# A layer kernel's opening: x loaded and normalised by pairs of tiles, on more queues and engines

## The edit

x comes in four transfers of two tiles instead of two of four. Wk, Wq and the biases are issued from ScalarE's queue, behind its warm-up activation, instead of SyncE's. Statistics go by pairs of tiles; tiles 0 and 1 are scaled apart from tiles 2 and 3, and ScalarE normalises tile 0, GpSimd tile 1, VectorE tiles 2 and 3. TensorE transposes each tile of x after a wait for that tile alone. The first two products take their six terms in another order and wait for each operand where it is first used. Both first parts of `kq0` and `kq1` are made ahead of the middle parts, and one of the middle parts (`kq1`'s) is sent from ScalarE's queue. The ones rows and Wo are issued behind the first products' parts. The plan has six matmuls fewer that keep TensorE busy (twelve instead of eighteen ahead of `kq0`), and `wq0` stands ahead of `x0`.

```diff
...
     PLAN = """
-        w10 wk0 w4 x0 x1 wq0 w4 kq0 kq1 w8 wr0 wv0 x3 at1 x2 bt1 kq2 kq3 v2 lt0 4mx lg0 2mx bo v0 mx router kq4.0 mx
+        w8 wk0 w2 wq0 w2 x0 x1 kq0 kq1 w8 wr0 wv0 x3 at1 x2 bt1 kq2 kq3 v2 lt0 4mx lg0 2mx bo v0 mx router kq4.0 mx
         choice kq4.1 kq4 mx wo0 mx v1 mx kq5.0 mx kq5.1 2mx kq5 2mx v3 2mx at0 m mx bt0 3mx h0.0 2mx h0.1 2mx h0 2mx st
         ht0 2mx st mx st mx h1.0 mx h1.1 h1 st pv 2mx st m 2mx 2st h2.0 2mx h2.1 h2 2mx pv ht1 st mx st 2mx y0.0 y0.1
         2mx y0.2 y0 mx pv ht2 2mx st mx h3.0 mx h3.1 2mx h3 st 2mx pv kq6.0 kq6.1 2mx kq6 2mx st mx kq7.0 2mx kq7.1 mx
...
     fills = [k[0] for w, k in pe_jobs if w == "fill"]
     opening = [f for f in fills if f[0] not in ("h", "ht", "y") and not (f[0] == "kq" and f[1] >= EARLY)]
+    scaled = [(0, 2), (2, HB), (HB, T)]
     SPLIT = ("wk", "wq", "wv", "x", "at")
     reader = {"wk": "dve", "wq": "dve", "x": "dve", "kq": "kq", "wr": "act", "lt": "act", "lg": "dve", "wv": "dve",
               "at": "dve", "v": "dve", "bt": "act", "wo": "act", "h": "dve", "ht": "act", "y": "dve"}
...
-    dve_jobs = [("stats", (0,)), ("norm_x", (0,))]
+    dve_jobs = [("stats", (0,)), ("stats", (1,)), ("scale_x", (0,)), ("scale_x", (1,)), ("norm_x", ())]
     pool_jobs = []
     dma_jobs = []
-    dma_jobs += [("part", (i, n)) for n in range(3) for i in (0, 1)]
+    BY_ACT = (1, 1)
+    dma_jobs += [("part", (i, n)) for n in range(3) for i in (0, 1) if (i, n) != BY_ACT] + [("ones", 0)]
     for w, k in pe_jobs:
         if w == "fill":
...
                 dve_jobs.append(("rest", (i,)))
                 if i in LOW_BY_POOL:
                     pool_jobs.append(("low", i))
-                else:
-                    dve_jobs.append(("low_part", (i,)))
+                elif i == 1:
+                    dve_jobs += [("low_part", (0,)), ("low_part", (1,))]
                 if i == 3:
                     dma_jobs += [("part", (i, n)) for n in range(3) for i in (2, 3)]
             elif what == "kq":
...
                 dve_jobs.append(("low", (k[0],)))
                 if k[0] == ("wk", 0):
                     dve_jobs.append(("bias", ()))
-                elif k[0] == ("wq", 0):
-                    dve_jobs += [("stats", (1,))]
+                elif k[0] == ("x", 1):
+                    dve_jobs += [("stats", (2,)), ("stats", (3,))]
             elif what == "lg":
                 dve_jobs.append(("lg", ()))
             elif what in ("v", "h", "y"):
...
             dma_jobs.append(("m", k[0]))
     at = dve_jobs.index(("rest", (0,)))
-    dve_jobs[at + 1:at + 1] = [("scale_x", (1,))]
-
-    act_jobs = [("std", 0)]
+    dve_jobs[at + 1:at + 1] = [("scale_x", (2,))]
+
+    act_jobs = [("std", 0), ("std", 1), ("norm_x", 0)]
     for w, k in pe_jobs:
         if w == "fill":
             if k[0] in split_fills:
...
                 if i < EARLY:
                     act_jobs.append(("high_part", i))
                     if i == 0:
-                        act_jobs.append(("std", 1))
-                    act_jobs.append(("middle", i))
+                        act_jobs.append(("std", 2))
+                    elif i == 1:
+                        act_jobs += [("middle", 0), ("middle", 1), ("part", BY_ACT)]
+                    else:
+                        act_jobs.append(("middle", i))
                 else:
                     act_jobs.append(("late_parts", i))
             elif reader[k[0][0]] == "act":
...
             return [x[:].rearrange("p c n -> p (c n)") for x in w_T[what]]
-        l_x = [sem(f"l_x{j}") for j in range(2)]
+        l_x = [sem(f"l_x{q}") for q in range(T // 2)]
         l_w = {n: sem(f"l_{n}") for n in ("wk", "wq", "wv", "wo", "a", "b", "wr")}
         l_bkq = sem("l_bkq")
         l_bv = sem("l_bv")
...
         s_xn1 = sem("s_xn1")
+        s_xn_act = sem("s_xn_act")
+        s_xn_pool = sem("s_xn_pool")
...
         @block.sync
         def _(sp):
-            sp.dma_start(x_sb[:, 0:HB, :], xin[:, 0:HB, :]).then_inc(l_x[0], 16)
-            sp.dma_start(x_sb[:, HB:T, :], xin[:, HB:T, :]).then_inc(l_x[1], 16)
-            for n, w in (("wk", Wk), ("wq", Wq)):
-                sp.dma_start(w_raw[n], w.rearrange("(a p) c -> p a c", p=P)).then_inc(l_w[n], 16)
-            for a in range(C):
-                for to, b in ((bias_k, bk), (bias_q, bq)):
-                    sp.dma_start(to[:, a:a + 1], b[a * P:(a + 1) * P].rearrange("(h d) -> d h", d=DH),
-                                 allow_slow_non_contiguous=True).then_inc(l_bkq, 16)
+            for q in range(T // 2):
+                sp.dma_start(x_sb[:, 2 * q:2 * q + 2, :], xin[:, 2 * q:2 * q + 2, :]).then_inc(l_x[q], 16)
             sp.dma_start(wr_raw, Wr).then_inc(l_w["wr"], 16)
             sp.dma_start(br_all[:], br.partition_broadcast(P)).then_inc(l_br, 16)
             sp.dma_start(w_raw["wv"], Wv.rearrange("(a p) c -> p a c", p=P)).then_inc(l_w["wv"], 16)
...
             for a in range(C):
                 sp.dma_start(b_raw[:, a], B[:, a * P:(a + 1) * P, :].rearrange("e p r -> p e r"))\
                   .then_inc(l_w["b"], 16)
-            sp.wait_ge(s_ones, 1)
-            sp.dma_start(stack["k"][KR:MR, :, :], ones_row[:].unsqueeze(1).broadcast_to([MR - KR, H, S]))\
-              .then_inc(s_kone, 16)
-            sp.dma_start(w_raw["wo"], Wo.rearrange("(a p) c -> p a c", p=P)).then_inc(l_w["wo"], 16)
-
             def to_stack(k):
                 i, n = k
                 w, c, j = kq_items[i]
...
                         sp.dma_start(stack[w][s:KR:PARTS, c * 8:c * 8 + 8, j * HALF:(j + 1) * HALF],
                                      parts[:, i % NPT, n, :]).then_inc(s_stack[i][n], 16)
+            def ones_and_wo(_):
+                sp.wait_ge(s_ones, 1)
+                sp.dma_start(stack["k"][KR:MR, :, :], ones_row[:].unsqueeze(1).broadcast_to([MR - KR, H, S]))\
+                  .then_inc(s_kone, 16)
+                sp.dma_start(w_raw["wo"], Wo.rearrange("(a p) c -> p a c", p=P)).then_inc(l_w["wo"], 16)
+
             def maximum_rows(u):
                 g, j = units[u]
                 sp.wait_ge(m_row, u + 1)
...
                              mrow[:, u % 2, :]).then_inc(m_there[u], 16)
             for what, i in dma_jobs:
-                {"part": to_stack, "m": maximum_rows}[what](i)
+                {"part": to_stack, "ones": ones_and_wo, "m": maximum_rows}[what](i)
             for k in range(2 * NQ):
                 q, j, c, t = share_of(k)
                 if any(quarters[n][1] == j for n in range(q + 1, NQ)):
...
                 last = nc.gpsimd.memset(prio[:, e:e + 1], float(E - e))
             last.then_inc(s_prio, 1)
+            pool.wait_ge(s_norm, 1)
+            nc.gpsimd.tensor_scalar(xn_sb[:, 1, :], x_sb[:, 1, :], rstd[:, 1:2], nmr[:, 1:2], ALU.mult, ALU.add)\
+              .then_inc(s_xn_pool, 1)
             nc.gpsimd.memset(v_aug[:, :, :, DH:VW], 0.0).then_inc(s_vone, 1)
             pool.wait_ge(s_vone, 1)
             nc.gpsimd.memset(v_aug[:, :, :, DH:DH + 1], 1.0).then_inc(s_vone, 1)
-            pool.wait_ge(s_norm, 2)
+            pool.wait_ge(s_norm, 3)
             for t in range(HB, T):
                 nc.gpsimd.tensor_scalar(xn_sb[:, t, :], x_sb[:, t, :], rstd[:, t:t + 1], nmr[:, t:t + 1],
                                         ALU.mult, ALU.add).then_inc(s_xn1, 1)
             pool.wait_ge(s_xn1, HB)
-            pool.wait_ge(s_xn, HB)
+            pool.wait_ge(s_xn_pool, 1)
+            pool.wait_ge(s_xn_act, 1)
+            pool.wait_ge(s_xn, 2)
             def hide(s):
                 pool.wait_ge(exp_done, 2 * s + 2)
...
         def _(act):
             act.wait_ge(s_eps, 1)
             nc.scalar.activation(warm[:], eps[:], ACT.Sqrt).then_inc(s_warm, 1)
+            for n, w in (("wk", Wk), ("wq", Wq)):
+                act.dma_start(w_raw[n], w.rearrange("(a p) c -> p a c", p=P)).then_inc(l_w[n], 16)
+            for a in range(C):
+                for to, b in ((bias_k, bk), (bias_q, bq)):
+                    act.dma_start(to[:, a:a + 1], b[a * P:(a + 1) * P].rearrange("(h d) -> d h", d=DH),
+                                  allow_slow_non_contiguous=True).then_inc(l_bkq, 16)
             def take(f):
                 act.wait_ge(filled, at_fill[f] + 1)
...
             def copy_fill(f, dst):
                 nc.scalar.copy(dst, take(f)[:, 0:dst.free_size()]).then_inc(read_act, 1)
-            def std_of(j):
-                act.wait_ge(s_mv, j + 1)
-                nc.scalar.activation(std[:, j * HB:(j + 1) * HB], mv[:, j * HB:(j + 1) * HB, 1], ACT.Sqrt,
-                                     bias=eps[:, 0:1]).then_inc(s_std, 1)
+            def std_of(n):
+                lo, hi = scaled[n]
+                act.wait_ge(s_mv, hi // 2)
+                nc.scalar.activation(std[:, lo:hi], mv[:, lo:hi, 1], ACT.Sqrt, bias=eps[:, 0:1]).then_inc(s_std, 1)
+
+            def normalise_x(_):
+                act.wait_ge(s_norm, 1)
```

(65 more changed lines are left out.)

## The computation

```python
x = x                                     # (1024, 256), f32
xn = (x - mean(x)) / sqrt(var(x) + 1e-5)  # per row
Q = (xn @ Wq.T + bq) * scale; K = (xn @ Wk.T + bk) * scale; V = xn @ Wv.T + bv   # 16 heads of 16
attn = softmax(causal(Q @ K.T)) @ V @ Wo.T + bo
logits = xn @ Wr.T + br                   # 8 experts
e = argmax(softmax(logits)); w = max(softmax(logits))
ffn = (xn @ A[e].T) @ B[e].T / 64 * w     # rank 64
out = x + attn + ffn
```

## The kernel as it stood

| | before |
|---|---|
| median of 3 runs | 209.26 us (209.06 to 209.5) |
| the profiled execution's own time | 209.32 us |
| its span in the trace | 207.6 us |
| TensorE matmul busy | 192.4 us (93%) |
| VectorE busy | 145.6 us (70%) |
| ScalarE busy | 109.2 us (53%) |
| GpSimd busy | 47.7 us (23%) |
| mean granted clock of TensorE | 0.992 |

### Its profile

The page is one execution under the profiler, slowest core; times in us unless marked ns, Lnnn a source line. Parts: engine busy times, 40 slices in busy tenths (PEclk is TensorE's granted clock), DMA queues, the critical chain, the costliest instruction groups (busy, mean ns, idle before and its releaser), DMA issues.

```text
span 207.6 us, 3645 instructions
## 1 busy us (share of the span) xinstructions
PE 192.4 (93%) x1246; PEld 98.0 (47%) x1246; DVE 145.6 (70%) x439; ACT 109.2 (53%) x162; POOL 47.7 (23%) x80
## 2 busy tenths in 40 slices
PE   3995996979999999999999999999999999999982
PEld 1554865644455455543444334463454543354551
DVE  1787279899778997999777895786895954603232
ACT  2446343235533533457645884366554768686830
POOL 8113289050221084100121002200012100233220
PEclk9999999699999999999999999999999999999999
DMA  6898574350000065000000000000000000000112
GB/s 207 228 244 200 143 203 128 82 156 0 0 2 3 3 158 147 5 0 0 3 2 0 2 3 0 2 0 3 0 0 3 3 2 2 3 2 0 54 52 101
DMA packets 13908, 11.13 MB, mean 54 GB/s; under 512 B 3802, under 2 KB 13858, under 8 KB 13890
## 3 DMA queue, kind: packets, MB, share of 16 engines
q1 hardware_dynamic: 13890, 10.90, 19.4%
HBM read 3.42 MB, written 1.05 MB: 22 GB/s over the span
## 4 chain that ended last, share of the span: by engine, by line
PE 75%; DVE 15%; issue 4%; ACT 2%; DMA 2%; POOL 2%; POOLq 0%; DVEq 0%; ACTq 0%
PE bank L1092 17%; PE bank L978 16%; PE st L1071 15%; PE bank L847 7%; PE bank L961 6%; DVE masked L774 4%; PE st L847 4%; DVE pm L772 3%; PE bank L1056 3%; DMA x_sb<-in_L_attn_X 2%; PE bank L853 2%; PE bank L1018 2%; POOL xn_sb L478 1%; PE st L906 1%; PE bank L1010 1%
## 5 line engine op out<-in xcount | busy, mean ns | idle before, releaser
L630 ACT ACTIVATE prob<-st 128x1024 f32<-128x1024 f32 (+3 forms) x96 | 74.5, 810 | 45.1 <-PE st L1071 44.5
L774 DVE CUSTOM_DVE_ANT_0 masked<-bank,causal 128x128 bf16<-128x128 f32 (+3 forms) x128 | 59.8, 486 | 16.6 <-PE bank L978 15.5
L978 PE MATMUL bank<-k_stack,q_stack 96*128 96x512 bf16 (+3 forms) x192 | 56.7, 336 | 4.0 <-DVE pm L774 2.7
L772 DVE TENSOR_REDUCE pm<-bank 128x1 f32<-128x512 f32 x64 | 44.0, 688 | 9.4 <-PE bank L978 9.0
L486 POOL TENSOR_SCALAR_AFFINE_SELECT prob<-prob 128x512 f32<-128x512 f32 x32 | 20.3, 634 | 123.6 <-ACT prob L630 123.6
L1071 PE MATMUL st<-q_stack,k_stack 98*128 98x512 bf16 (+3 forms) x192 | 44.0, 327 | 0.0
L1092 PE MATMUL bank<-prob,v_aug 128*32 128x512 f32 (+3 forms) x400 | 41.0, 484 | 0.4 <-POOL prob L486 0.4
L978 PEld LDWEIGHTS bank<-k_stack,q_stack 96*128 96x128 bf16 x192 | 17.3, 97 | 46.1 <-DVE pm L774 21.5
L1071 PEld LDWEIGHTS st<-q_stack,k_stack 98*128 98x128 bf16 x192 | 16.4, 98 | 16.4 <-ACT prob L630 4.8
L961 PE MATMUL bank<-b_T,hmT 128*128 128x256 f32 x64 | 17.4, 386 | 0.0
L847 PE MATMUL bank<-a_T,xnT 128*128 128x512 f32 x48 | 16.6, 451 | 0.1
(11 more groups left out here) (124 smaller groups left out, 183.4 us busy)
## 6 DMA issues: line engine op xcount, KB each, us to landing
k_stack<-parts SPq DMA_DIRECT2D x24, 128.0 KB, 2.5
q_stack<-parts SPq DMA_DIRECT2D x24, 128.0 KB, 2.4
x_sb<-in_L_attn_X SPq DMA_DIRECT2D x2, 512.0 KB, 4.1
out_dram<-x_sb SPq DMA_DIRECT2D x4, 256.0 KB, 2.1
prob<-in_L_ffn_A SPq DMA_DIRECT2D x1, 512.0 KB, 4.6
prob<-in_L_ffn_B SPq DMA_DIRECT2D x2, 256.0 KB, 5.6
prob<-in_L_attn_Wk SPq DMA_DIRECT2D x1, 256.0 KB, 4.8
prob<-in_L_attn_Wq SPq DMA_DIRECT2D x1, 256.0 KB, 5.0
```

Of the source, the lines that this page charges most:

```text
L630: nc.scalar.activation(prob[:, s % NP, 2 * hp:2 * hp + 2, 0:w], st[hp][:, :, 0:w], ACT.Exp)\
L772: nc.vector.reduce_max(pm[:, u % 2, 0, h, b:b + 1], src[:, 0:w], AX.X).then_inc(mx_taken, 1)
L774: nc.vector.tensor_tensor_reduce(out=masked[:, i % 2, 0:w], in0=src[:, 0:w], in1=causal[:, HALF - w:HALF], scale=1.0, scalar=LOW, op0=ALU. ...
L978: nc.tensor.matmul(mx_bank[i % 2][:, 0:w], stack["q"][0:KR, hh, qb * P:(qb + 1) * P], stack["k"][0:KR, hh, k0:k0 + w], start=True, stop=Tr ...
```

## Expected

The prediction took a serial chain through the opening, from loading x to the first products, to bound the kernel; the third product about 0.75 us earlier gave 209.26 - 0.75 = 208.5 us, range 207.4 to 209.5.

## Timing with the edit

Change in run time: +0.91%.

The changed kernel takes 211.23 us (median of 6 runs, 210.29 to 211.84), the kernel before 209.18 us (median of 6 on the same occasion): a ratio of 1.0091, 95% interval 1.0073 to 1.0109 (the ratios with intervals are those on record; they are not exactly the quotients of the medians). It is slower by about 2 us.

What follows compares the result with a forecast made beforehand.

Steps and rivals of the forecast that it cites:

- The piece that counts: Opening: second half of x, normalised on GpSimd until 17.29 us, gates the third product at 20.79 us; to start about 0.75 us earlier.
- the landing of the biases: Opening, before Wq's low half on VectorE: bias load issued last at about 5.1 us, 3.6 us to landing, arriving near 8.8 us.
- ScalarE's issues: Opening: six transfers at about 0.5 to 0.6 us each after warm-up ends at 2.29 us; first square root waits until about 5.8.
- the 0.69 that the forecast gave them: First half of x: VectorE normalises two tiles in 0.69 us instead of four in 1.38; half normalised at about 7.7 us.
- Transposing by arrival: Second half of x, after GpSimd's normalising: transposing tiles as they arrive saves up to 0.5 us before the third product.
- two issues of a stack part on ScalarE: Before the third product: 0.6 us each, ahead of ScalarE's high halves, taking back most of the saving from transposing by arrival.
- the forecast's sum: Third product starts about 0.75 us earlier, stages behind keep their length: 209.26 - 0.75 = 208.5 us.
- the forecast's fear: Opening: thinner warm-up lets TensorE's clock fall, one way to about 210.0 us; slower by over 0.2% given 0.18.

## Looking back

### Why the prediction was wrong

The main cause of the slowdown is the move of the bias loads to ScalarE's queue. They landed at about 11.06 us, VectorE stopped 0.95 us for them in the middle of its opening, and with the biases alone put back on SyncE's queue the kernel took 209.63 us instead of 211.23 (before: 209.16 beside it). Leaving the transfers and only moving VectorE's work on the biases behind other work that was ready gave 209.39 us.

- **The piece that counts was named rightly.** The forecast took the second half of x, up to the third product (`kq2`, the first that needs this half), as what moves everything behind it, and let that product start 0.75 us earlier. It did move the rest: the third product came at 22.29 us instead of 20.79, 1.50 us late. The sum of the traces: statistics 1.48 us later, statistics to the start of GpSimd's normalising 0.18 us shorter, GpSimd 0.53 us longer (3.12 against 2.59), from its end to the third product 0.33 us shorter.
- **The step that failed is the landing of the biases.** The forecast saw that VectorE would have to stop for them, but reckoned an issue at about 5.1 us and the time to landing of before, 3.6 us, and so a landing near 8.8 us. By its own figures that is a stop of a few tenths, with the second half's statistics at about 11.0 us. The last of them was issued at 3.96 us, earlier than reckoned, but took 7.1 us; the stop was 0.95 us and the statistics began at 13.03 us. A time to landing belongs to the traffic in which it was measured: the change put more transfers in flight at once, and Wv, on the other queue, went from 3.4 to 7.1 us as well. Whether the other queue or this company made the biases late, no run tells apart. The Trainium skill ("DMA: Bandwidth & Descriptors", section "Issuing engines are not separate DMA queues") says that DMAs started by different engines run on the same 16 DMA engines and interleave. These times to landing agree with it.
- **ScalarE's issues did not hold its square root.** The forecast had six issues begin after ScalarE's warm-up activation ended at 2.29 us and block ScalarE until 5.8 us. The first was issued at 0.94 us, and the first square root ran at 4.94 us, as soon as its variances were there. What came late was x: the second pair landed at 5.28 us, where the whole first half had been there at 4.4 us.
- **Not seen at all: GpSimd's fill of `v_aug` beside VectorE's normalising.** The diff puts GpSimd's tile of x ahead of its fills, which so slid from 4.01 us to 7.18 us, under VectorE's two tiles. These took 2.26 us instead of the 0.69 that the forecast gave them. In the changed kernel this cost nothing, since the wait for the biases would have taken the time anyway: with the fills put back early the kernel took 211.26 us, and the stop for the biases grew from 0.95 to 2.45 us. Put into the kernel before by itself, the same overlap made 209.16 us into 210.95.
- **Transposing by arrival** was to save up to 0.5 us. The stretch in which it acts, from GpSimd's last tile to the third product, was 0.33 us shorter. The forecast let two issues of a stack part on ScalarE take most of that back. They did not: ScalarE was at work again at 18.73 us, and its high half of x's second half began at 19.53 us, as soon as TensorE's transposes were there. GpSimd's longer normalising took it back: four tiles took 3.12 us instead of 2.59, with both of VectorE's low parts (1.57 us together) now inside them, where before it was one. That this is the reason was not tested.
- **Part of the loss goes with TensorE's clock; that the clock causes it is not shown.** From the router's choice on VectorE to the first transposes of the maxima on TensorE, 7.38 us passed in the changed kernel's trace, where the granted clock stayed at 1.00. It was 8.28 us before, where the clock stood at 0.50 (1.2 of 2.4 GHz) from 37 to 40 us, 8.55 us with the fills early, where it was 0.50 from 39 to 41 us, and 8.00 us with the biases alone put back on SyncE's queue, where it was 0.50 from 38 to 41 us. So this stretch is about 0.6 to 1.2 us longer with a fall. TensorE waited 1.79 us for VectorE in this stretch in the kernel before and in the changed kernel alike, so this wait alone does not bring the fall. Over whole executions the difference varies. Of the changed kernel's six runs, the two with a mean clock of 0.996 or more took 210.29 and 210.59 us, the four at 0.989 to 0.992 took 211.10 to 211.84. With the biases alone put back, the five at 0.997 or more took 209.18 to 209.45 us, the four at 0.992 took 209.80 to 209.91. In the kernel before, executions at 0.992 and at 0.997 or 0.998 took the same time. With VectorE's work on the biases moved later, eight of ten runs stood at 0.996 or more, and these took 209.17 to 209.43 us. At a like clock that edit is thus worth about 1.1 us, near the 0.88 us by which its third product came earlier; the rest of its 1.84 us goes with the clock.

What stays open: why the clock falls in some executions and not in others of the same kernel. And with both delays removed (fills early, VectorE's work on the biases late) the kernel took 209.13 us, 1.0002 of before (0.9983 to 1.0022): the rest of the change brought no gain that can be measured. Its third product started at 21.17 us, still 0.38 us later than before and 1.13 us later than the 20.04 us that the forecast's sum gives. The trace shows a wait of 0.69 us for ScalarE's high half of Wq, which the forecast left out, and GpSimd's 0.53 us in that stretch. In that trace TensorE was slow in the opening: its four transposes of Wk took 1.06 us, against 0.60 us in the traces of the kernel before and of the changed kernel. So some of the wait may go with that execution and not with the kernel. That pace also bears on the forecast's fear that fewer matmuls to keep TensorE busy would slow it in the opening: between the two traces compared, Wk's transposes show no such difference, but no run isolates it.

### What to carry to other kernels

A transfer's time to landing is not a constant of the transfer: when loads go to a second queue, reckon the landing of the smallest and last of them again, and let the engine that works in order ask for it as late as its reader allows. When a job on GpSimd is put ahead of another, look at what the other now slides under on VectorE. Two delays in a row on one engine's list hide each other, so take away each alone and both together before naming a cause, and don't trust the chain of waits where it shows a long "issue".

### What the runs showed of the hardware

- One fill on GpSimd (128x2048 f32, 1.80 us) beside VectorE's `tensor_scalar` from SBUF to SBUF made one 128x256 f32 tile take 1.85 us, about as long as the fill itself, where four of them alone take 1.38 us. The same fill beside the statistics, from 4.01 us on, slowed nothing: a pair of them took 0.75 us with it and without. The Trainium skill ("SBUF — State Buffer", section "Who interferes with whom") has VectorE and GpSimd share one pair of ports as an exclusive lock, and `tensor_scalar` among the operations that can need it. The traces agree.
- DMA issues on ScalarE's queue went out while its table load ran (0.94 us, inside a load from 0.81 to 2.09 us) and ahead of the activation that stands before them in the program.
- In the kernel before, executions with a mean granted clock of 0.992 and of 0.997 took the same time (208.93 to 209.46 and 209.10 to 209.58 us; the second group at 0.997 and 0.998), though in the changed kernel the same difference went with about 1 us and with the biases put back with about 0.5 us. No run here explains that.
- The granted clock that the profile gives for the opening, 1.00 in all these traces, does not tell TensorE's pace there. Four transposes of Wk took 0.60 us in the changed kernel's trace and 1.06 us in that with both delays removed, both at a granted clock given as 1.00.
